# A two-layer graph network on one core: the first product of the node stage over 512 rows, with split rows in four buffers

**Profile.** How to read it: one execution, slowest core, us unless ns; L and a number is a source line. 1 busy time by engine, 2 the same in 40 slices (tenths; PEclk the granted TensorE clock), 3 DMA queues, 4 the chain that set the end, 5 groups by cost and what they waited for, 6 DMA issues and landing times.

```text
span 2353.5 us, 50011 instructions
## 1 busy us (share of the span) xinstructions
PE 2273.5 (97%) x13524; PEld 1994.0 (85%) x13524; DVE 1932.1 (82%) x5816; ACT 1140.8 (48%) x2664; POOL 1276.3 (54%) x999
## 2 busy tenths in 40 slices
PE   4999989999999979999999999998999999999996
PEld 3888877888888858888888888888999999999996
DVE  4777777777777767777777777778999999999997
ACT  3333333333333332222222222227888888888886
POOL 3224555444444424444444444435888888888887
PEclk9999999999999989999999999999999999999998
DMA  9996777667633334444444445436877888788884
GB/s 342 409 403 198 214 195 205 213 215 247 190 86 73 87 73 87 86 87 87 88 89 89 89 89 143 89 83 205 282 278 279 284 281 278 278 277 281 283 284 142
DMA packets 187551, 452.42 MB, mean 192 GB/s; under 512 B 23850, under 2 KB 95306, under 8 KB 187462
## 3 DMA queue, kind: packets, MB, share of 16 engines
q1 hardware_dynamic: 134470, 396.21, 48.1%
q0 software_dynamic: 50272, 52.68, 14.9%
q10 hardware_dynamic: 2720, 2.62, 0.3%
HBM read 259.02 MB, written 192.42 MB: 192 GB/s over the span
## 4 chain that ended last, share of the span: by engine, by line
PE 32%; DVE 23%; issue 8%; POOL 1%; DVEq 0%; DMA 0%; ACT 0%; POOLq 0%; ACTq 0%
PE psM L623 29%; DVE cst L1149 6%; DVE dst_row L1127 5%; DVE psM L1118 5%; DVE dst_row L1134 2%; DVE psS L1160 2%; PE psT L573 1%; DVE loA L886 1%; DVE loB L886 1%; DVE cnr L1140 1%; PE psS L586 0%; PE psS L584 0%; PE psM L667 0%; DVE cnr L1143 0%; PE psM L692 0%
## 5 line engine op out<-in xcount | busy, mean ns | idle before, releaser
L989 DVE SCALAR_TENSOR_TENSOR xg<-psM,cw,xg 128x256 f32<-128x256 f32 x1568 | 684.5, 478 | 324.7 <-PE psM L623 324.3
L623 PE MATMUL psM<-basis_hi,hiA 128*128 128x512 f32 x1960 | 792.8, 404 | 26.0 <-DVE loA L886 26.0
L623 PE MATMUL psM<-basis_hi,loA 128*128 128x512 f32 x1960 | 775.9, 396 | 0.0
L623 PE MATMUL psM<-basis_lo,hiA 128*128 128x512 f32 x1960 | 773.9, 395 | 0.0
L493 POOL DMA_INDIRECT agg<-magg,sidx x156 | 247.4, 1586 | 635.2 <-ACT magg L770 403.6
L623 PEld LDWEIGHTS psM<-basis_hi,hiA 128*128 128x128 f32 x1960 | 370.4, 189 | 95.5 <-issue 31.5
L623 PEld LDWEIGHTS psM<-basis_hi,loA 128*128 128x128 f32 x1960 | 369.7, 189 | 86.3
L623 PEld LDWEIGHTS psM<-basis_lo,hiA 128*128 128x128 f32 x1960 | 371.7, 190 | 65.6
L739 ACT ACTIVATE xg<-psM,cw 128x256 f32<-128x256 f32 x392 | 164.9, 472 | 367.1 <-DVE xg L1099 221.7
L550 POOL TENSOR_TENSOR xg<-dst_row,xg 128x512 f32<-128x512 f32 x196 | 253.2, 1292 | 130.9 <-DVE dst_row L1134 130.8
L543 POOL TENSOR_TENSOR xg<-xg,b_bc 128x512 f32<-128x512 f32 x196 | 253.9, 1301 | 1.0 <-ACT dst_row L847 1.0
(11 more groups left out here) (100 smaller groups left out, 4260.2 us busy)
## 6 DMA issues: line engine op xcount, KB each, us to landing
xg<-in_x_dram SPq DMA_DIRECT2D x196, 512.0 KB, 5.5
agg<-agg_init SPq DMA_DIRECT2D x194, 512.0 KB
basis_raw<-agg SPq DMA_DIRECT2D x98, 512.0 KB, 6.5
dst_row<-agg SPq DMA_DIRECT2D x98, 512.0 KB, 4.1
out_dram<-xg SPq DMA_DIRECT2D x97, 512.0 KB, 4.8
pre_e<-xg SPq DMA_DIRECT2D x98, 128.0 KB, 3.9
xg<-pre_e SPq DMA_DIRECT2D x98, 128.0 KB, 3.3
dst_row<-in_dst_dram SPq DMA_DIRECT2D x10, 625.0 KB, 11.5
```

What stands on the lines that cost most here:

```text
L623: last = pe.matmul(psM[b][:], h[:, k % 2, kh * P:(kh + 1) * P], w[:, kh, b * W2:(b + 1) * W2], start=(n == 0), stop=(n == 3 * KH - 1))
L989: dve.scalar_tensor_tensor(out=acc[:, s, j], in0=psM[b][:, j * D:(j + 1) * D], scalar=cw[:, s, n + 2:n + 3], in1=acc[:, s, j], op0=ALU.mul ...
```

**Timings so far.**

| what | value |
|---|---|
| time, median of 3 runs (lowest to highest) | 2358.14 us (2354.74 to 2358.42) |
| profiled execution: its own time; span of its trace | 2355.6 us; 2353.5 us |
| granted TensorE clock, share of full speed | 0.989 |
| 1900 to 2200 us (node stage): TensorE busy; VectorE; ScalarE; GpSimd | 300; 297.2; 258.2; 251.2 us |
| the same stretch: mean share of DMA engines busy; data moved | 0.81; 280 GB/s |
| the same stretch: halves passed (VectorE line 1127) | 80 in 300 us |
| node stage: product of 128 x 256 moving columns (line 667), start to start | 0.118 us |
| node stage: VectorE instruction on 128 x 512, start to the next one's start | 0.57 to 0.60 us |
| load of x, 512 KB, 1900 to 2200 us: issue to landing, median | 5.8 us |

**Computes.**

```python
def _rgcn_layer(h, basis, comp, loop_w, bias, src, dst, etypes, enorm):
    hsrc = h[src]
    coef = comp[etypes]
    msg = jnp.zeros_like(hsrc)
    for b in range(basis.shape[0]):                      # 10 matrices of 256 x 256
        msg = msg + coef[:, b:b + 1] * (hsrc @ basis[b])
    msg = msg * enorm
    agg = jax.ops.segment_sum(msg, dst, num_segments=h.shape[0])
    return agg + bias + h @ loop_w
...
h_init = jnp.maximum(_layernorm(x, axis=-1), 0.0)        # x: 50000 x 256
h = jax.nn.relu(_rgcn_layer(h_init, basis1, comp1, loop_w1, bias1, src, dst, etypes, enorm))
h = jax.nn.relu(_rgcn_layer(h, basis2, comp2, loop_w2, bias2, src, dst, etypes, enorm))
h = h + h_init
mu = h.mean(-1, keepdims=True)
var = ((h - mu) ** 2).mean(-1, keepdims=True)
return x + (h - mu) * jax.lax.rsqrt(var + LN_EPS) * ln_g + ln_b
```

**Change tried.** The first product runs once per group of 512 rows and output half instead of once per half group: in iteration q with h = q mod 2 it forms the output columns h x 128 to h x 128 + 127 of 512 rows, in six products of 512 moving columns. The transposes are regrouped to match (one half of the columns for 512 rows). The split rows lie in four buffers instead of two (hiC, loC, hiD, loD), in the space of the basis matrices, which the edge stages are done with. Normalised rows are now made six halves ahead instead of three, transposes four instead of two, the first product two instead of one. On TensorE the first product stands ahead of the transposes; on ScalarE and VectorE the order within an iteration changes as the diff shows. The small buffers hiA, loA, hiB and loB shrink to what the edge stages use.

```diff
--- before.py
+++ after.py
@@ -114,11 +114,11 @@
         sdif = sb("sdif", [P, HC])
 
         xg = sb("xg", [P, XC, TG * D])
-        sb("gap1", [P, 8])
-        hiA = sb("hiA", [P, 2, W2], F32R)
-        loA = sb("loA", [P, 2, W2], F32R)
-        hiB = sb("hiB", [P, 2, W2], F32R)
-        loB = sb("loB", [P, 2, W2], F32R)
+        sb("gap", [P, 8])
+        hiA = sb("hiA", [P, 2, D], F32R)
+        loA = sb("loA", [P, 2, D], F32R)
+        hiB = sb("hiB", [P, 2, D], F32R)
+        loB = sb("loB", [P, 2, D], F32R)
         same = sb("same", [P, 2, P], F32R)
         junk = sb("junk", [P, P])
         dup = sb("dup", [P, 2])
@@ -165,6 +165,11 @@
         psM = [ctx.enter_context(nc.psum_tensor(f"psM{i}", [P, W2], F32)) for i in range(NBK)]
         psS = ctx.enter_context(nc.psum_tensor("psS", [P, W2], F32))
         psH, psK = [psM[0], psM[1]], [psM[2], psM[3]]
+
+
+        split_hi = basis_hi[:, :, :].rearrange("p k n -> p (k n)")[:, 0:8 * W2].rearrange("p (s w) -> p s w", w=W2)
+        split_lo_ = basis_lo[:, :, :].rearrange("p k n -> p (k n)")[:, 0:8 * W2].rearrange("p (s w) -> p s w", w=W2)
+        hiC, loC, hiD, loD = split_hi[:, 0:4], split_lo_[:, 0:4], split_hi[:, 4:8], split_lo_[:, 4:8]
         y_even = psM[4]
         cmv = psS[:, 0:4].rearrange("p (r c) -> p r c", c=2)
 
@@ -637,61 +642,57 @@
             def nodes_c(it):
                 for k in range(TA):
                     q = TA * it + k
+                    h = k % 2
                     if ran(q + 2, NQ):
-                        pe.wait_ge(c_h0, q + 3)
-                        after(pe, c_hi, q + 1)
-                        after(pe, c_lo, q + 1)
-                        if isinstance(q, int) and q == -2:
-                            pe.wait_ge(e[1]["lo"], ET)
-                        for kh in range(KH):
-                            for j in range(2):
-                                c = (kh * 2 + j) * P
-                                last = pe.matmul(psT[k % 2][:, c:c + P],
-                                                 h0[:, (k + 2) % HD, j * D + kh * P:j * D + (kh + 1) * P], ident[:],
-                                                 start=(c == 0), stop=True, is_transpose=True, skip_group_check=True)
-                        last.then_inc(c_tr, 1)
-                    if ran(q + 1, NQ):
                         if isinstance(q, int) and q < 2:
                             pe.wait_ge(e[1]["comb"], CH * ET)
                             pe.wait_ge(e[1]["init"], 2 * ET)
-                        pe.wait_ge(c_hi, q + 2)
-                        pe.wait_ge(c_lo, q + 2)
-                        after(pe, c_hi2, q)
-                        after(pe, c_lo2, q)
-                        s = (k + 1) % 2
-                        for nh in range(KH):
-                            o = psH[s][:, nh * 2 * P:(nh + 1) * 2 * P]
-                            for kh in range(KH):
-                                c = kh * 2 * P
-                                for w, h in ((loop_hi, hiA), (loop_hi, loA), (loop_lo, hiA)):
-                                    pe.matmul(o, w[:, 0, kh, nh * P:(nh + 1) * P], h[:, s, c:c + 2 * P],
-                                              start=(nh == 0 and kh == 0 and w is loop_hi and h is hiA), stop=False,
-                                              skip_group_check=True)
-                        if (k + 1) % 2 == 0:
-                            pe.wait_ge(c_a1[(k + 1) // 2 % AS], 16 * (TA // 8 * it + (k + 1) // 8 + 1))
-                        a = a1[:, (k + 1) // 2 % AS, half(k + 1)]
-                        for nh in range(KH):
-                            for j in range(2):
-                                c = (nh * 2 + j) * P
-                                last = pe.matmul(psH[s][:, c:c + P], a[:, j * D + nh * P:j * D + (nh + 1) * P], ident[:],
-                                                 start=False, stop=True, is_transpose=True, skip_group_check=True)
+                        pe.wait_ge(c_hi, q - h + 4)
+                        pe.wait_ge(c_lo, q - h + 4)
+                        after(pe, c_hi2, q + 1)
+                        after(pe, c_lo2, q + 1)
+                        n = 0
+                        for kh in range(KH):
+                            u = (k + 2) // 2 * 2 + kh
+                            for w, t in ((loop_hi, hiC), (loop_hi, loC), (loop_lo, hiC)):
+                                pe.matmul(psH[h][:], w[:, 0, kh, h * P:(h + 1) * P], t[:, u % 4],
+                                          start=(n == 0), stop=False, skip_group_check=True)
+                                n += 1
+                        if h == 0:
+                            pe.wait_ge(c_a1[(k + 2) // 2 % AS], 16 * (TA // 8 * it + (k + 2) // 8 + 1))
+                        for j in range(TG):
+                            last = pe.matmul(psH[h][:, j * P:(j + 1) * P],
+                                             a1[:, (k + 2) // 2 % AS, j * D + h * P:j * D + (h + 1) * P], ident[:],
+                                             start=False, stop=True, is_transpose=True, skip_group_check=True)
                         last.then_inc(c_m1, 1)
+                    if ran(q + 4, NQ):
+                        pe.wait_ge(c_h0, q - h + 6)
+                        after(pe, c_hi, q + 3)
+                        after(pe, c_lo, q + 3)
+                        if isinstance(q, int) and q == -4:
+                            pe.wait_ge(e[1]["lo"], ET)
+                        for j in range(TG):
+                            last = pe.matmul(psT[h][:, j * P:(j + 1) * P],
+                                             h0[:, ((k + 4) // 2 * 2 + j // 2) % HD,
+                                                j % 2 * D + h * P:j % 2 * D + (h + 1) * P], ident[:],
+                                             start=(j == 0), stop=True, is_transpose=True, skip_group_check=True)
+                        last.then_inc(c_tr, 1)
                     if ran(q, NQ):
                         if isinstance(q, int) and q == 0:
                             pe.wait_ge(s_loop_hi, 2)
                             pe.wait_ge(s_loop_lo, 2)
-                        pe.wait_ge(c_hi2, q + 1)
-                        pe.wait_ge(c_lo2, q + 1)
+                        pe.wait_ge(c_hi2, q - h + 2)
+                        pe.wait_ge(c_lo2, q - h + 2)
                         after(pe, c_v, q - 1)
-                        s = k % 2
-                        for j in range(2):
-                            o = psK[s][:, j * D:(j + 1) * D]
+                        for r in range(2):
+                            o = psK[h][:, r * D:(r + 1) * D]
                             for nh in range(KH):
-                                c = (nh * 2 + j) * P
-                                for h, w in ((hiB, loop_hi), (hiB, loop_lo), (loB, loop_hi)):
-                                    last = pe.matmul(o, h[:, s, c:c + P], w[:, 1, nh, :],
-                                                     start=(j == 0 and nh == 0 and h is hiB and w is loop_hi),
-                                                     stop=(j == 1 and nh == KH - 1 and h is loB), skip_group_check=True)
+                                u = k // 2 * 2 + nh
+                                c = (2 * h + r) * P
+                                for t, w in ((hiD, loop_hi), (hiD, loop_lo), (loD, loop_hi)):
+                                    last = pe.matmul(o, t[:, u % 4, c:c + P], w[:, 1, nh, :],
+                                                     start=(r == 0 and nh == 0 and t is hiD and w is loop_hi),
+                                                     stop=(r == 1 and nh == KH - 1 and t is loD), skip_group_check=True)
                         last.then_inc(c_m2, 1)
 
             node_loop(pe, nodes_c)
@@ -823,34 +824,35 @@
             def nodes_c(it):
                 for k in range(TA):
                     q = TA * it + k
-                    if ran(q + 2, NQ):
-                        act.wait_ge(c_tr, q + 3)
-                        after(act, c_m1, q + 1)
-                        act.activation(hiA[:, k % 2], psT[k % 2][:], ACT.Relu).then_inc(c_hi, 1)
+                    h = k % 2
                     if ran(q - 2, NQ):
                         act.wait_ge(c_mv, q - 1)
                         after(act, c_rstd, q - 3)
                         act.activation(cstd[:, k % 2], cmv[:, :, 1], ACT.Sqrt, bias=eps[:]).then_inc(c_std, 1)
-                    if ran(q + 3, NQ):
-                        j = k + 3
+                    if ran(q + 6, NQ):
+                        j = k + 6
                         if j % 2 == 0:
                             act.wait_ge(c_x[x_slot(j)], 16 * (it + j // TA + 1))
-                        if isinstance(q, int) and q == -3:
+                        if isinstance(q, int) and q == -6:
                             act.wait_ge(e[1]["same"], ET)
                             act.wait_ge(n_nmr[0], 1)
-                        if isinstance(q, int) and q == TA - 3:
```

(48 more changed lines are left out.)

**Outcome.** Run time went up by 1.6%.

| | before | after |
|---|---|---|
| time, median (lowest to highest) | 2357.72 us (2354.74 to 2358.42), 4 runs | 2394.88 us (2393.20 to 2396.31), 4 runs |
| ratio after to before, 95% interval | | 1.016 (1.0142 to 1.0177) |
| profiled execution, span | 2353.5 us | 2392.7 us |
| one group of 512 rows, steady part | 7.50 us | 7.82 us |

The changed kernel is slower by 37 us. The two traces are compared in three stretches. The marks are instructions that both kernels have on VectorE: the last step that combines statistics of x after the edge stages (`sdif<-sdif`), the first and the last addition of agg2 (`psM<-psM,dst_row`), and the end of the span.

A forecast was written before the change was run, and what follows sets the result against it. The prediction took VectorE to set the pace in the steady node stage, with TensorE just behind. It summed 2358 + 11 (lost filler) + 3 (chain waits) + 2 (pipeline fill) = 2374 us, range 2357 to 2398.

The forecast's parts named there:

- VectorE sets the pace before, and the wider columns act on an engine that is not last: Steady node stage: VectorE needs 7.50 us a group, TensorE 7.46; wider columns save TensorE about 0.07 us, which becomes idle time.
- the rival for a faster kernel: VectorE's even spacing hides a wait for TensorE; 0.07 us for each of 98 groups comes off, 2351 us; faster: chance 0.12.
- The lost filler on VectorE: Odd iterations: statistics directly follow the residual addition they read, starting 0.71 us later instead of 0.60; 11 us over 98 groups.
- Waits in the chain from the transposes to the next first product: Transposes, ScalarE's rounding and VectorE's low part have only the second product to hide behind before the next first product; 3 us.
- A deeper pipeline to fill: Filling the deeper pipeline was claimed to cost some 2 us more.
- Late loads of x as a risk: Loads of x are needed three half groups earlier, about as they land; a late one would stall ScalarE, raising the range.

**Why the prediction had the direction right and the size wrong.**

The prediction said slower, 2374 us; the kernel took 2394.88 us beside 2357.72, so the loss was 37 us and not 16. The main cause is a circle of waits through TensorE, ScalarE and VectorE. It takes 7.82 us for each group of 512 rows where the kernel before took 7.50, and the steady part of the node stage grew by 31.6 us. The prediction had 3 us for such waits. Point by point:

- **VectorE sets the pace before, and the wider columns act on an engine that is not last: held.** With the wide product kept and every engine in the old order, a group took 7.50 us as before, and the kernel 2360.03 us beside 2355.31. That also refutes the rival for a faster kernel, that VectorE's even spacing hid a wait for TensorE.
- **The lost filler on VectorE (in odd iterations no independent instruction stands any more between the residual addition and the statistics that read it), 11 us: the gap was there, but it was not what the kernel waited for.** It was 0.72 us instead of 0.60. Moving a small product of 128x2 into it, with nothing else changed, left the kernel at 2394.63 us. Only where the transposes stood first did the same move count, 2377.63 to 2370.78 us. The residual addition also lost loA, which had stood between it and the addition of agg2 that it reads. In the changed kernel two small products stand there, and the residual addition starts 0.87 us after the addition of agg2; with one of them moved away it started after 0.80 us and no sooner.
- **Waits in the chain from the transposes to the next first product, 3 us: this is the step that failed.** The prediction named the chain and then put a small allowance on it, with no row behind it, instead of following the chain until it came back to its start. It closes: first product of an even iteration, first product of the odd one, hiD on ScalarE, loD and then loC on VectorE, and loC is what the next even first product reads. That takes 7.82 us, more than the 7.50 us that VectorE needs in the old order, and it set the pace: 0.32 us for each of 97.5 groups are 31 us. Opening the circle by putting transposes, hiC and loC first took 17 us off (2377.63 us) with the lost filler still in place; with all the old order back, the steady part took 731.21 us beside 730.53.
- **The two costs overlap, so they do not simply add.** With the circle open and the filler still missing, a group took 7.68 us: VectorE's own order then costs 17.9 us in the steady part, where the prediction had 11. The closed circle adds 13.7 us to that, where the prediction had 3. With the 5.9 us of the start, where it had 2, these make 37.5 us.
- **A deeper pipeline to fill, 2 us: too small, and also without a row.** From the end of the edge stages to the first addition of agg2 the changed kernel took 19.52 us instead of 13.61, 5.9 us more; 4.8 us of it stayed with the old order. ScalarE now normalises three halves in a row before its first rounding, and TensorE begins the first product at the lower of its two clocks. The busy times of the changed kernel in this start (PE, PEld, DVE, ACT and POOL busy us with counts, PEclk, DMA share, GB/s) are:

```profile
1598.00:1602.00 4.00, 1.97 (x8) 1.57 (x8) 1.37 (x3) 3.78 (x8) 1.99 (x2) 0.50 0.63 237
1602.00:1606.00 4.00, 3.00 (x8) 2.34 (x9) 0.69 (x1) 1.23 (x3) 4.00 (x4) 0.50 0.59 117
1606.00:1610.00 4.00, 3.17 (x22) 2.64 (x20) 1.89 (x3) 3.29 (x7) 0.56 (x1) 0.99 0.96 375
```

  and of the kernel before:

```profile
1598.00:1602.00 4.00, 2.70 (x13) 2.70 (x14) 1.38 (x2) 2.79 (x6) 2.63 (x3) 0.50 0.38 102
1602.00:1606.00 4.00, 4.00 (x32) 4.00 (x32) 1.29 (x2) 2.18 (x6) 2.96 (x4) 0.85 0.64 159
```

  In the changed kernel the granted clock is 0.50 (1.2 GHz) from 1598 to 1606; TensorE had stood idle for 3.79 us ahead of the transposes there and for 2.11 us ahead of the first product. But the kernel before ran its earliest first product at the lower clock too: from its start to the next step its 12 products of 256 columns took 2.71 us, the 6 of 512 columns in the changed kernel 2.70 us. So on this product the clock makes no difference between the two. The first product begins 1.5 us later behind the end of the edge stages, and the other 4.4 us come behind its start: three first products now stand ahead of the earliest second product, where there were two, and the third waited 1.88 us for loC. This is read from the traces; no run changed the lead alone.
- **Late loads of x as a risk: did not come.** ScalarE waited 1.8 us in all for them over the whole execution. The upper end of the range, 2398 us, was put there for this risk, so that 2394.88 us lies below it is luck.

On the gap itself the Trainium skill bears twice. Its page "VectorE: DVE Perf Modes", section "The DRAIN you can't avoid", tells of a chain of copies that took as long with a semaphore after each as with one after the last, and its section "Rules for kernel authors" says to mind the number of chained instructions and not their semaphores. For an instruction that reads the one ahead of it the measurement here differs and decides: one of 128x512 that does not read the one ahead starts 0.60 us behind it, and the statistics, which do, start 0.72 us behind. The page "Perfetto Trace Analysis", section "DVE / Act Engine Instruction", says that a record ends with the acknowledged write and that the semaphore becomes visible after that. The trace agrees: the residual addition's record is 0.69 us long, and the statistics start 0.72 us after its start.

**What to carry to other kernels.**

Where two engines are both nearly always busy (in the changed kernel TensorE 290.9 and VectorE 294.6 of 300 us), judge a new order by the circle that it makes. Follow a buffer from the instruction that fills it through every engine, in the order in which each runs its program, until the same instruction comes again. Compare that length with the busiest engine's own time: here 7.82 us with 7.68 us for VectorE in nearly the same order and 7.50 us in the old one. Keep what feeds the other engine's next iteration (here transposes, hiC and loC) ahead of what is needed later; that alone took 17 us off. On VectorE, keep an independent instruction of full size between a result and its reader: with a small one between, the reader still started 0.72 us after the writer.

**What the runs showed of the hardware.**

On VectorE, an instruction that read the result of the one ahead started 0.72 us after it instead of 0.60 where the result went to SBUF (statistics behind the residual addition). Where the result went to PSUM, its reader started 0.80 to 0.81 us after it (residual addition behind the addition of agg2, with a reciprocal of 128x2 between them). The two cases differ in the instructions too, so that the memory makes the difference is not shown. A product of 512 moving columns on TensorE took 0.23 us from start to start at the full clock and 0.43 us at the granted clock of 0.50:

```profile
1604.42 0.63 PE L658 MATMUL psM<-basis_hi,loop_hi 128*128 128x512 f32 x1
1604.84 0.63 PE L658 MATMUL psM<-basis_lo,loop_hi 128*128 128x512 f32 x1
1605.27 0.63 PE L658 MATMUL psM<-basis_hi,loop_lo 128*128 128x512 f32 x1
```

These rows are of the changed kernel, TensorE's timeline at the start of the node stage.
